# Reordered first loads, the first layer norm's sums on ScalarE and one comparison in the expert choice

### Which function is being tuned?

```python
x = x + tanh(g_xattn[0]) * L0_xattn(layernorm(x), ctx)   # per token: 16 heads against 16 heads, softmax
x = x + tanh(g_ffn[0])   * L0_ffn(layernorm(x))          # two of 8 experts per token
x = x + tanh(g_xattn[1]) * L1_xattn(layernorm(x), ctx)   # attention over 64 tokens
x = x + tanh(g_ffn[1])   * L1_ffn(layernorm(x))          # routed experts, two shared ones

# choice of experts in L0_ffn; the int32 cast drops the fraction
h = mod(x_flat[:, :2].sum(axis=1).astype(int32), 8);  sel = [h, mod(h + 1, 8)]
```

### Which lines change?

The loads are issued in another order: x, a one-partition copy of the bias row, the context and the first part of the small weights come first, and the rest of the weights, the broadcast bias rows and the others behind them; the four zero fills of the scatter buffers move into the schedule. The first chunk's stages stand earlier in its sixteen halves, with the second half of its keys and values behind the queries. TensorE starts when three constants of VectorE and the first weights are there, and waits for the others at half 24. From chunk 1 on the sums of the first norm are made on ScalarE: four Copy instructions with a running sum at k = 12, four Square instructions with a running sum at k = 0; VectorE makes the mean and the variance plus epsilon from them in one small instruction each, with the constants in PSUM. In the expert choice two comparisons against 17 thresholds and a subtraction become one comparison against 34 thresholds.

```diff
+    if s == -1:
+        return {3: [(1, "kv0", 0)], 5: [(0, "xt0", 0)], 7: [(0, "q", 0)], 8: [(1, "kv1", 0)]}.get(k, [])
...
+        sums0, spill = sb("sums0", [P, 2, TILES]), x2[1]
...
+            sp.dma_start(x0[:], x_v[0]).then_inc(ld_x.sem, 16)
+            sp.dma_start(bias_raw[:], bias_rows[0:BG].unsqueeze(0)).then_inc(s_bias, 16)
+            sp.dma_start(ctx_t[:], ctx_in[:, 0:CH]).then_inc(ld_ca.sem, 16)
+            sp.dma_start(ws[:, 0:WO], w_small[:, 0:WO]).then_inc(s_ws, 16)
             sp.dma_start(gates_raw[:, 0:2], g_x.partition_broadcast(P)).then_inc(s_g, 16)
             sp.dma_start(gates_raw[:, 2:4], g_f.partition_broadcast(P)).then_inc(s_g, 16)
-            sp.dma_start(x0[:], x_v[0]).then_inc(ld_x.sem, 16)
-            sp.dma_start(ctx_t[:], ctx_in[:, 0:CH]).then_inc(ld_ca.sem, 16)
-            sp.dma_start(ws[:], w_small).then_inc(s_ws, 16)
+            sp.wait_ge(s_ws, 16)
+            sp.dma_start(ws[:, WO:WSMALL], w_small[:, WO:WSMALL]).then_inc(s_ws, 16)
             sp.dma_start(brow[:], bias_rows.partition_broadcast(P)).then_inc(s_rows, 16)
             sp.dma_start(bcol[:], bias_cols).then_inc(s_cols, 16)
             sp.dma_start(w2u_sb[:, :, :].rearrange("p a n -> p (a n)"), w2u).then_inc(s_w2u, 16)
             sp.wait_ge(s_pool, POOL_CONSTS)
-            for b in range(len(BLOCKS)):
-                sp.dma_start(xs[b][8 * GT * RT:ROWS].rearrange("(k p) d -> p k d", p=P),
-                             zrow[:].unsqueeze(1).broadcast_to([P, SPARE, 2 * D])).then_inc(st_zero.sem, 16)
...
-                if k == 7 and has(p + 1):
+                if k == (7 if p > 0 else 10) and has(p + 1):
...
+                if 24 <= half < 24 + 4 * len(BLOCKS) and half % 4 == 0:
+                    sp.dma_start(xs[half // 4 - 6][8 * GT * RT:ROWS].rearrange("(k p) d -> p k d", p=P),
+                                 zrow[:].unsqueeze(1).broadcast_to([P, SPARE, 2 * D])).then_inc(st_zero.sem, 16)
...
-                pool.iota(thr_i[:], pattern=[[1, TRUNC_MAX]], base=1, channel_multiplier=0).then_inc(s_pool, 1)
-                pool.iota(mod_i[:], pattern=[[1, E0], [E0, MOD_K]], base=-2 * E0, channel_multiplier=0).then_inc(s_pool, 1)
+                pool.iota(thr_i[:, 0:TRUNC_MAX], pattern=[[1, TRUNC_MAX]], base=1, channel_multiplier=0).then_inc(s_pool, 1)
+                pool.iota(thr_i[:, TRUNC_MAX:2 * TRUNC_MAX], pattern=[[1, TRUNC_MAX]], base=-TRUNC_MAX, channel_multiplier=0).then_inc(s_pool, 1)
+                pool.iota(mod_i[:], pattern=[[1, E0], [E0, MOD_K]], base=TRUNC_MAX - 2 * E0, channel_multiplier=0).then_inc(s_pool, 1)
...
+                    emptied(pool, "kv1", a)
...
             def weights():
-                act.wait_ge(s_ws, 16)
+                act.wait_ge(s_ws, 32)
                 act.activation(wg_parts[:, 0:E1], ws[:, WG:WSMALL], ACT.Copy)
                 act.activation(wg_high[:, E1:2 * E1], ws[:, WG:WSMALL], ACT.Copy, scale=0.0)
                 act.activation(wg_high[:, 0:E1], ws[:, WG:WSMALL], ACT.Copy).then_inc(s_act0, 1)
-                act.wait_ge(s_pool, POOL_CONSTS)
-                act.activation(ones_r[:], ones[0:1, :], ACT.Copy)
-                act.wait_ge(s_rows, 16)
-                act.activation(bias_hi[:], brow[0:1, 0:BG], ACT.Copy).then_inc(s_act0, 1)
+                act.wait_ge(s_g, 32)
+                act.activation(tg[:], gates_raw[:], ACT.Tanh).then_inc(s_act0, 1)
+                act.wait_ge(s_cols, 16)
...
+            def sums_of_rows(c):
+                if has(c - 1):
+                    act.wait_ge(ln_stats[0].sem, ln_stats[0].at(c - 1))
+                act.wait_ge(ld_x.sem, ld_x.at(c))
+                for j in range(TILES):
+                    last = act.activation(spill[:, j, :], x0[:, j, :], ACT.Copy, accum_out=sums0[:, 0, j:j + 1])
+                last.then_inc(sums0_s.sem, 1)
+            def sums_of_squares(c):
+                act.wait_ge(ln_stats[0].sem, ln_stats[0].at(c, 1))
+                for j in range(TILES):
+                    last = act.activation(spill[:, j, :], x0[:, j, :], ACT.Square, bias=nmean[:, 0, j:j + 1], accum_out=sums0[:, 1, j:j + 1])
+                last.then_inc(sums0_s.sem, 1)
...
-            act.wait_ge(s_g, 32)
-            act.activation(tg[:], gates_raw[:], ACT.Tanh).then_inc(s_act0, 1)
-            weights()
-            act.wait_ge(s_cols, 16)
+            act.wait_ge(s_pool, 4)
+            act.activation(ones_r[:], ones[0:1, :], ACT.Copy)
+            act.wait_ge(s_bias, 16)
+            act.activation(bias_hi[:], bias_raw[:], ACT.Copy).then_inc(s_act0, 1)
...
+                if half == 4:
+                    normed(0, lambda j: xn0[:, j, :], lambda j: x0[:, j, :], 0)
                 if k == 5 and has(p):
                     keys_values(p, 0)
-                if k in (5, 6) and has(p):
+                if k in (5, 6) and has(p) and p > 0:
                     normed(0, lambda j: xn0[:, j, :], lambda j: x0[:, j, :], p, (0, 1) if k == 5 else (2, 3))
                 if k == 6 and has(a):
                     exp_heads(a, 0)
-                if k == 7 and has(p):
+                if k == (7 if p > 0 else 9) and has(p):
                     keys_values(p, 1)
-                if k == 8 and has(p):
+                if half == 14:
+                    weights()
+                if k == (8 if p > 0 else 6) and has(p):
                     plain(xt0[:], "xt0", p)
                 if k in (10, 11) and has(r):
                     normed(1, lambda j: row[:, j, D:2 * D], lambda j: row[:, j, 0:D], r, (0, 1) if k == 10 else (2, 3))
-                if k == 11 and has(p):
+                if k == (11 if p > 0 else 8) and has(p):
                     plain(q_sb[p % 2][:, :, :].rearrange("p j d -> p (j d)"), "q", p)
...
+                if k == 12 and has(p + 1):
+                    sums_of_rows(p + 1)
+                if k == 0 and has(p) and p > 0:
+                    sums_of_squares(p)
...
+                dve.wait_ge(ld_x.sem, ld_x.at(0))
+                norm_stats(0, lambda j: x0[:, j, :], 0)
+                step(dve.memset(sm("mean"), -1.0 / D))
+                step(dve.memset(sm("eps"), EPS))
+                dve.wait_ge(s_act0, 1)
+                step(dve.tensor_tensor(out=bias_lo[:], in0=bias_raw[:], in1=bias_hi[:].bitcast(F32), op=ALU.subtract))
+            def later_consts():
+                def step(ins):
+                    ins.then_inc(s_dve0, 1)
                 dve.wait_ge(s_pool, POOL_CONSTS)
-                step(dve.tensor_copy(thr[:], thr_i[:]))
+                step(dve.tensor_scalar(thr[:, 0:TRUNC_MAX], thr_i[:, 0:TRUNC_MAX], 1.0 - 2.0 ** -24, None, ALU.mult))
+                step(dve.tensor_copy(thr[:, TRUNC_MAX:2 * TRUNC_MAX], thr_i[:, TRUNC_MAX:2 * TRUNC_MAX]))
                 step(dve.tensor_copy(modv[:], mod_i[:]))
                 step(dve.tensor_copy(base[:], base_i[:]))
                 step(dve.tensor_copy(full[:], full_i[:]))
                 step(dve.tensor_copy(tile_f[:], tile_i[:]))
-                dve.wait_ge(s_act0, 1)
+                dve.wait_ge(s_act0, 3)
                 step(dve.tensor_scalar(tgh[:], tg[:, 2:3], 0.5, None, ALU.mult))
-                dve.wait_ge(s_act0, 2)
                 step(dve.tensor_tensor(out=wg_parts[:, E1:2 * E1], in0=ws[:, WG:WSMALL], in1=wg_parts[:, 0:E1].bitcast(F32), op=ALU.subtract))
-                dve.wait_ge(s_act0, 3)
-                step(dve.tensor_tensor(out=bias_lo[:], in0=brow[0:1, 0:BG], in1=bias_hi[:].bitcast(F32), op=ALU.subtract))
                 dve.wait_ge(s_dve0, DVE_CONSTS)
                 dve.wait_ge(s_rows, 16)
...
+            def means_of_rows(c):
+                if c == 1:
+                    dve.wait_ge(s_dve0, 2)
+                dve.wait_ge(sums0_s.sem, sums0_s.at(c - 1, 1))
+                dve.wait_ge(ln_rstd[0].sem, ln_rstd[0].at(c - 1))
+                dve.tensor_tensor(out=nmean[:, 0, :], in0=sums0[:, 0, :], in1=sm("mean"), op=ALU.mult).then_inc(ln_stats[0].sem, 1)
+            def variances_of_rows(c):
+                dve.wait_ge(sums0_s.sem, sums0_s.at(c - 1))
+                dve.scalar_tensor_tensor(out=ve[:, 0, :], in0=sums0[:, 1, :], scalar=1.0 / D, in1=sm("eps"), op0=ALU.mult, op1=ALU.add).then_inc(ln_stats[0].sem, 2)
...
-                hs = sm("hsum").unsqueeze(2).broadcast_to([P, TILES, TRUNC_MAX])
-                th_ = thr[:].unsqueeze(1).broadcast_to([P, TILES, TRUNC_MAX])
-                dve.tensor_tensor(out=hge[:], in0=hs, in1=th_, op=ALU.is_ge).then_inc(s, 1)
-                dve.scalar_tensor_tensor(out=hle, in0=hs, scalar=-1.0, in1=th_, op0=ALU.mult, op1=ALU.is_ge).then_inc(s, 1)
+                hs = sm("hsum").unsqueeze(2).broadcast_to([P, TILES, 2 * TRUNC_MAX])
+                th_ = thr[:].unsqueeze(1).broadcast_to([P, TILES, 2 * TRUNC_MAX])
+                dve.tensor_tensor(out=hge[:], in0=hs, in1=th_, op=ALU.is_gt).then_inc(s, 1)
+                dve.wait_ge(pick.sem, pick.at(r, 2))
```

(53 more changed lines are left out.)

### Where does the old version spend its time?

One profiled execution on the slowest core, in us unless ns is written; L12 is line 12 of the kernel. 1 busy time (PEld: TensorE's weight loads), 2 busy tenths in 40 slices (PEclk: granted clock), 3 DMA queues, 4 the chain that ended last, 5 costly groups with the idle time before them and its releaser, 6 DMA issues.

```text
span 1289.8 us, 24022 instructions
## 1 busy us (share of the span) xinstructions
PE 1145.9 (89%) x7496; PEld 970.2 (75%) x7496; DVE 982.2 (76%) x2217; ACT 641.6 (50%) x1698; POOL 693.5 (54%) x421
## 2 busy tenths in 40 slices
PE   5489875699978999699899999999999999999998
PEld 3256543589857898589788789889888888888886
DVE  2999999999999899998645453535677777777765
ACT  2333331456544565365454546464455555656564
POOL 3889997998978987989440110101033333333311
PEclk9985675799998999799899999999999999999999
DMA  6233431789838897489765355553111111111100
GB/s 228 90 106 132 139 122 65 223 290 277 264 107 265 271 284 215 161 251 286 245 206 187 115 175 170 177 169 101 32 34 34 34 34 34 33 34 34 33 9 17
DMA packets 134252, 183.20 MB, mean 142 GB/s; under 512 B 11056, under 2 KB 68592, under 8 KB 134128
## 3 DMA queue, kind: packets, MB, share of 16 engines
q1 hardware_dynamic: 129008, 169.10, 41.9%
q0 software_dynamic: 5120, 12.59, 2.9%
HBM read 145.99 MB, written 35.65 MB: 141 GB/s over the span
## 4 chain that ended last, share of the span: by engine, by line
PE 58%; DVE 26%; issue 7%; POOL 5%; ACT 3%; DMA 1%; SPq 0%; DVEq 0%; POOLq 0%; ACTq 0%
PE ZB L1367 7%; PE YB L1381 6%; DVE q_sb L975 6%; PE YD L1422 5%; DVE s L950 4%; PE ZD L1333 4%; PE ZD L1335 4%; PE ZD L1334 4%; PE YB L1422 3%; PE MC L1329 2%; PE ZB L1333 2%; PE ZB L1335 2%; PE ZB L1334 2%; PE MA L1329 2%; POOL prod L625 2%
## 5 line engine op out<-in xcount | busy, mean ns | idle before, releaser
L735 ACT ACTIVATE hid<-ZB,w2b 128x128 f32<-128x128 f32 x768 | 214.8, 377 | 160.1 <-PE YB L1381 82.4
L613 POOL TENSOR_TENSOR prod<-q_sb,kv_sb 128x2048 f32<-128x2048 f32 x48 | 216.4, 4509 | 54.2 <-DVE q_sb L975 34.2
L625 POOL TENSOR_TENSOR prod<-s,kv_sb 128x2048 f32<-128x2048 f32 x48 | 215.5, 4511 | 7.9 <-DVE q_sb L975 7.8
L1367 PE MATMUL ZB<-bt,w1b 128*128 128x128 f32 x1536 | 211.8, 283 | 6.9 <-ACT hid L735 6.1
L601 POOL TENSOR_TENSOR rstd<-ve,neghalf 128x4 f32<-128x4 f32 x64 | 65.7, 1027 | 264.7 <-DVE ve L904 264.4
L1367 PEld LDWEIGHTS ZB<-bt,w1b 128*128 128x128 f32 x1536 | 195.3, 199 | 9.7 <-issue 9.1
L657 POOL TENSOR_TENSOR own_prod<-own_prod,prod 128x512 f32<-128x512 f32 x44 | 56.4, 1281 | 209.0 <-ACT prod L767 208.8
L1179 DVE TENSOR_TENSOR prod<-own_prod,ZD 128x512 f32<-128x512 f32 x102 | 69.9, 685 | 99.6 <-ACT own_prod L757 76.9
L1381 PE MATMUL YB<-w2b,hid 128*128 128x128 f32 x1024 | 143.2, 284 | 0.0
L1381 PEld LDWEIGHTS YB<-w2b,hid 128*128 128x128 f32 x1024 | 130.8, 197 | 13.8 <-ACT hid L735 8.6
L757 ACT ACTIVATE own_prod<-ZD 128x512 f32<-128x512 f32 x102 | 61.1, 599 | 108.7 <-PE ZD L1335 107.1
(11 more groups left out here) (268 smaller groups left out, 2452.8 us busy)
## 6 DMA issues: line engine op xcount, KB each, us to landing
w2b<-in_w SPq DMA_DIRECT2D x96, 516.0 KB
w1b<-in_w SPq DMA_DIRECT2D x96, 512.0 KB
xb<-xs SPq DMA_DIRECT2D x96, 128.0 KB
ctx_t<-in_ctx SPq DMA_DIRECT2D x24, 256.0 KB, 2.7
x2d<-x2s SPq DMA_DIRECT2D x48, 128.0 KB
x<-in_x SPq DMA_DIRECT2D x16, 256.0 KB
xs<-zrow SPq DMA_DIRECT2D x4, 1024.0 KB, 10.7
xrow<-in_x SPq DMA_DIRECT2D x16, 256.0 KB, 3.9
```

The lines of the kernel that those rows point to most:

```text
L613: pool.tensor_tensor(out=prod[:, t % 2, :].rearrange("p (h e d) -> p h e d", h=HEADS, e=HEADS), in0=q.unsqueeze(2).broadcast_to([P, HEADS, ...
L625: pool.tensor_tensor(out=prod[:, (t + 1) % 2, :].rearrange("p (h d e) -> p h d e", h=HEADS, e=HEADS), in0=s0[:, t, :, :].unsqueeze(2).broa ...
L735: act.activation(hid[n % 2][:, j, k * RT:(k + 1) * RT], ZB[j // 2][:, at:at + RT], ACT.Relu, bias=w2b[t % 3][:, k, e, FJ * D + j:FJ * D + ...
L1367: last = pe.matmul(ZB[j // 2][:, at:at + RT], w1b[t % 2][:, k, e, j * P:(j + 1) * P], bt[t % 2][:, k * RT:(k + 1) * RT], start=True, stop= ...
```

### How fast was the old version?

| | before |
|---|---|
| median of 3 runs (lowest to highest) | 1292.67 us (1292.2 to 1294.85) |
| the profiled execution, its span | 1291.83 us, 1289.8 us |
| busy: PE, VectorE (DVE), ScalarE (ACT), GpSimd (POOL) | 1145.9, 982.2, 641.6, 693.5 us |
| chain that ended last | PE 58%, DVE 26%, issue 7%, POOL 5%, ACT 3%, DMA 1% |

### What was predicted before the run?

It took VectorE as fullest for long stretches up to about 600 us, GpSimd close behind, TensorE fuller from 240 to 360 us. Sum: 1292.7 - 8 (start) - 9 (VectorE's work) + 3 (ScalarE) = 1278.7, about 1279 us; range 1267 to 1290.

### What happened to the run time?

The kernel needs nearly the same time, 0.42% less.

| | before | after |
|---|---|---|
| median of 5 runs (lowest to highest) | 1292.69 us (1292.2 to 1294.85) | 1286.47 us (1284.67 to 1292.28) |
| the profiled execution, its span | | 1289.08 us, 1286.9 us |

The changed kernel is 6.2 us faster by the medians; the ratio of the times is 0.9958, with a 95% interval from 0.9943 to 0.9974.

What follows compares the result with a forecast made beforehand.

Steps and rivals of the forecast that it cites:

- 9 us for VectorE's saved work: First norm and expert choice, 15 chunks: 27 us of VectorE's work removed, less than half on the path, 9 us saved.
- GpSimd as the next limit: Attention stage: GpSimd, busy 108.04 of 120 us, leaves only 7 us in 120 before it limits instead of VectorE.
- the start, 8 us: Kernel start: first product on GpSimd at 15 to 17 us instead of 24.30, about 8 us saved.
- everything behind it moves forward whole: Behind the start: all later work comes earlier by the full gain of the first product, about 8 us.
- ScalarE's charge, 3 us: Expert stretches: ScalarE's eight added instructions a chunk, in two lumps of about 2 us, cost 3 us.
- The named way: Expert stretches: ScalarE's lumps delay the activations that TensorE waits for, charged at 3 us.

### Why was the prediction wrong: the direction held, the size did not?

**Main cause.** The measured 6.2 us come from the reordered start and from the one comparison in the expert choice. With the new start alone, norm and comparisons as before, the kernel gained 4.1 us; with the one comparison beside it 7.2 us, 3.1 more (the 95% intervals of the two touch). The move of the first norm to ScalarE, the largest piece of the change by VectorE's busy time, gave nothing: with the norm put back on VectorE the kernel took 1285.58 us, with it on ScalarE 1286.47. Between these two VectorE works 19.9 us less from 60 to 645 us and waits 19.4 us more for one instruction, the residual add behind TensorE's output projection (26.3 us with the norm on VectorE, 45.7 with it on ScalarE).

**The first step that failed: 9 us for VectorE's saved work.** The prediction took some 27 us of work off VectorE over 15 chunks, 1.5 us of norm and 0.3 us of comparisons in each, and counted a third of it as time. The runs give 5.2 us, and by no common share: some 2.1 of the norm's 22.5 us and 3.1 of the comparison's 4.5. The 2.1 is from a kernel in which neither engine makes the sums, so that VectorE saves its norm and ScalarE pays nothing: it took 1283.54 us, 2.1 us less than with the norm on VectorE, and even that lies inside the intervals. Once a chunk VectorE hands the scaled heads to TensorE and needs the projection back; the norm stood between the two and filled a wait. That way took 147.9 us over 16 chunks with the norm on VectorE, 147.0 with it on ScalarE, and 119.4 when TensorE made the projection earlier. The one comparison stands in the other part of the round, where VectorE is idle for only 17 to 18 us; over 15 chunks that part fell from 439.9 to 435.4 us with it. VectorE's busy share of 96% from 120 to 240 us named the engine, but not which of its instructions were paid for.

**GpSimd as the next limit: wrong.** The prediction expected GpSimd to take over. In the changed kernel VectorE waited 45.7 us for the residual add from 60 to 645 us, and its waits show none for GpSimd's products. TensorE took over: it holds 74% of the chain after, 58% before. GpSimd's products came next only with the projection earlier, where VectorE waited 7.4 us for them.

**The second step that failed: the start, 8 us, "everything behind it moves forward whole".** It was sized twice too large: the start alone gained 4.1 us. The first product was forecast at 15 to 17 us and came at 15.10, 9.2 us earlier, but the first residual add came only 5.2 us earlier with the new start alone (66.28 us for 71.45). VectorE's small constants, now made later, ran beside GpSimd's products: in the changed kernel one instruction on 17 columns took 4.38 us, up to the end of the second product. With these constants made ahead of the products as well, the first residual add came 9.2 us earlier, and the start alone gained 6.8 us in place of 4.1. That fits the Trainium skill, page "SBUF — State Buffer", section "Who interferes with whom": VectorE's copies, casts and scalar operations can need a port pair that GpSimd holds for a whole instruction, while on this chip its reductions never do. The trace agrees: beside the second product the reduction took 2.27 us, its usual length.

**ScalarE's charge, 3 us: right in size, in part by luck.** Between the kernel with the sums on neither engine and the change lie 3.1 us. The named way is in the traces: TensorE waits 8.1 us for the expert activations in the change and 0.8 us without the sums. But eight passes a chunk that wait for nothing cost 2.9 us too, with the norm on VectorE, where TensorE waits only 2.4 us for those activations; so the passes cost time in another way as well, which the runs do not show. The prediction also left out that ScalarE has new waits in order, for the load of x and for VectorE's mean (4.5 and 30.5 us in the change). With the statistics made on both engines these waits were not much longer (7.7 and 29.7 us), and yet the kernel gained nothing (1293.26 us).

**What stays open.** Putting the output projection earlier cut the wait for the residual add from 45.7 to 15.0 us and the time by 3.0 us only; small waits for GpSimd and TensorE came up elsewhere. What sets a chunk's period once that wait is short was not settled. Why the norm's statistics on VectorE cost 6.8 us when ScalarE makes the sums as well, and at most some 2 us when it does not, is not shown either. The granted TensorE clock from 120 to 240 us averaged 0.63 of full speed before and 0.58 after, so TensorE was for much of it at the lower of its two levels (1.2 and 2.4 GHz); whether the projection came late for that was not tested.

With the measured terms the sum is 1292.7 - 4.1 - 3.1 - 2.1 + 3.1 = 1286.5 us. It has to come out, as each term is the difference of two neighbouring kernels; against the forecast the start is 3.9 us short, VectorE's work 3.8, and ScalarE's charge 0.1 over.

### What carries over to other kernels?

Before work is taken off the fullest engine, find which wait that engine runs into next: if the work stands between handing something to another engine and needing its answer, its removal can come back as a longer wait (19.9 us less work, 19.4 us more waiting here), while a much smaller saving in a part almost without waits is paid (3.1 us here). Work moved to an engine that runs in order brings its waits along, and whatever stands behind them in that order waits too. At a start, follow the gain to the next consumer: a first product 9.2 us earlier was worth 4.1 us with VectorE's setup in its way and 6.8 us without.

### What did the runs show of the hardware?

A VectorE cast of 8 columns, 0.16 us when GpSimd was idle, took 4.45 us when it was issued beside a GpSimd product of 2048 columns; it ended with that product. Which of the small instructions was caught went with when it came: a scalar multiply in the changed kernel, this cast in the kernel with the new start alone. On ScalarE a pass over 128 columns with a running sum is two instructions in the trace, 304 ns for the Copy and 196 for the read of the accumulator, 394 and 193 for the Square.
